# Two attention layers and routed experts on one core: the first set of images is 11 instead of 12, and its tiles stand in the steps from iteration 17's sixth on

## The chip, the core and the metric

The kernel runs on one of the eight cores of a Trainium2 chip. Five engines work side by side, each with an instruction queue of its own that it takes strictly in order: TensorE (PE, with its weight loads as PEld), VectorE (DVE), ScalarE (ACT), GpSimd (POOL) and SyncE (SP, which only issues DMAs here). They wait for each other by semaphores. The metric is the device time of one execution in microseconds (us).

## The reference

The input is 16 images of 16x16 positions with 128 channels. Each is normalized by groups and goes through a windowed attention of 16 heads, is normalized by rows and goes through a second attention of 8 heads over all 256 positions, and then through a mixture of 8 experts, of which each token takes the two with the highest logits:

```
x = x + _L0_conv_ref(_gn(x), ...)             # 8x8 windows, 16 heads of 32, softmax with a position bias
t = x as tokens (4096 rows of 128)
t = t + _L1_attn_ref(_ln_t(t), ...)           # 8 heads of 16 over the 256 tokens of an image
u = _ln_t(t)
logits = u @ router_w.T + router_b
topk_val, topk_idx = jax.lax.top_k(logits, 2)
weights = softmax(topk_val)
h1, h2 = split(u @ fc1_w[e].T + fc1_b[e])     # 256 and 256, for each chosen expert e
y = (silu(h1) * h2) @ fc2_w[e].T + fc2_b[e]   # 128
t = t + sum over the two chosen e of weights[e] * y
```

All of it is float32; some products are split into two float32r parts.

## The kernel before, in words

**The pipeline of images.** Iterations i = -2 to 21 run through one program (`pipeline`, L421), each in eight steps n = 0 to 7. In one iteration nine images stand at nine stages, named X, G, A, M, Bm, T, R, L, K; K is image i-6, L image i-5, R image i-4, T image i-3, Bm image i-2, M image i-1, A image i. A and M are the window attention and the projections of the second; Bm and T are the scores, the exponentials and the heads of the second; R adds and normalizes; L makes the router's logits and choices; K counts them, makes places, and POOL scatters the token rows (`rec`) into lists by expert in HBM (`slots`, L631: four scatters of 128 rows for each image). Every engine has its part of the same step written out in the same order, so what stands ahead in a step on an engine also goes first. The last image is 15: A is done after iteration 15, Bm after 17, T after 18, R after 19, L after 20, K after 21.

**Exponentials.** In each step of Bm and T, PE makes transposed scores of one head into bank pTB (L1564), ACT takes their exponential into `ptb` (L863), and PE may write pTB again only after that. Two steps of eight (n = 0 and n = 4) have the maxima turned through the same bank as well (L1632, then ACT's L884).

**Tiles.** The experts' work is cut into tiles of 256 list rows, 39 at most. A tile goes: SP gathers its 256 rows (`gather`, L495) into `xt`; PE turns them into bank pG (`turn_tokens`, L1436); DVE copies them to `xs` (L1145); ACT copies the expert's weights from `fw` to `ws` (`weights`, L764); PE makes h1 in bank pOA and h2 in bank pSA (`tile_hidden`, L1443); ACT takes silu of h1 (`gate`, L773); DVE multiplies (`gated`, L1153); PE projects into pM (L1455); ACT evicts (L781); PE turns back into pTB (`turn_rows`, L1465); DVE weights the rows (`weighted`, L1175) into `yo`; POOL scatters them to HBM (`rows_depart`, L619, two scatters of 128 rows). At the end the rows are read back by token (`yc`, L563 and L927), added and written out (L568).

**Two sets.** Tiles can be made from the lists of the first SPLIT = 12 images before the others are routed, as far as whole tiles of those are certain: FULL = 17 tiles. Their table is computed by `whole_tiles` on DVE in the iteration in which K is image 11 (iteration 17). The other 22 tiles need the counts of all 16 images (`other_tiles`, iteration 21), and all scatters of all 16 images landed. The table `BESIDE` says in which steps tiles 0 to 14 stand; the rest come after the last iteration, in a loop of their own. In those steps PE does `tile_hidden` ahead of the step's own work and `tile_rest` behind it; ACT, DVE and POOL do their part of the tile at the end of the step.

**What has to be there for tile 0.** `fw` (L548 to L551: 3 MB of expert weights in two DMAs, then two with 4-word and 1-word runs) lies in the memory that q, k and v of the window attention used, so SP issues it behind iteration 16. ACT's `weights(0)` waits for all four of them (`d_fw`). It stands at step 4 of the iteration in which K is image SPLIT, as do `turn_tokens(0)` on PE and `tokens(0)` on DVE. SP issues the first six gathers at the start of that iteration.

**PE's clock.** Where PE has little to do, `keep_awake` (L1414) puts in matmuls into pG that nobody reads, four in each step of iteration 17 and of steps 0 to 4 of iteration 18.

## Time and profile before

| | |
|---|---|
| median of 3 runs | 651.49 us (650.43 to 654.38) |
| the profiled execution | 655.43 us, of which the span is 653.4 us |
| mean granted TensorE clock | 0.96 |
| PE busy | 87% of the span, 6306 matmuls |
| DVE, ACT, POOL busy | 68%, 63%, 60% |
| DMA | 63.07 MB, 97 GB/s on the mean |

All times below count from the span's start. A row of a timeline has start, duration, engine, line, operation, what it writes and reads, and in brackets how long the engine stood idle before it and what ended that. "SPq" and "ACTq" are the queues that issue DMAs. Line numbers are those of the kernel before.

### The profile page before, as it was taken

The page shows a single profiled execution, that of the slowest core. Times are in us where ns is not written, and L with a number is a line of the kernel's source. Part 1 is how long each engine was busy: PE and PEld are TensorE (multiplying, and loading weights), DVE is VectorE, ACT ScalarE, POOL GpSimd, SP SyncE. Part 2 cuts the span into 40 slices and gives each one's busy share as a digit, 9 for nine tenths or more (in the row PEclk, how much of TensorE's full clock was granted, in tenths as well). Part 3 has the DMA queues.
Part 4 walks back from the last instruction along what each step waited for, and adds up shares of the span by engine and source line. Part 5 has one row for each costly group of instructions (what it writes and reads, how often), then busy time and mean ns, then how long its engine had stood idle before and what let it go on. Part 6 is the DMA issues. An engine that isn't in the chain of part 4 may idle for free.

```text
span 653.4 us, 18074 instructions
## 1 busy us (share of the span) xinstructions
PE 567.7 (87%) x6306; PEld 465.0 (71%) x6306; DVE 442.1 (68%) x1327; ACT 409.7 (63%) x915; POOL 390.8 (60%) x502
## 2 busy tenths in 40 slices
PE   3777889999998999999999989998887989899970
PEld 3666677777777777777878768776665877788850
DVE  4534687688787887877867778786563758466573
ACT  2453677777876878778767676854445655466630
POOL 5657655545555766766757675574253587766661
PEclk9787999999999999999979898999899999999995
DMA  7320223314224233242341413222462222333375
GB/s 206 87 105 1 56 89 105 82 64 120 57 76 129 49 117 79 80 132 53 105 119 34 135 38 117 62 96 61 97 201 75 70 83 73 95 87 91 109 250 177
DMA packets 54510, 63.07 MB, mean 97 GB/s; under 512 B 12978, under 2 KB 47794, under 8 KB 53906
## 3 DMA queue, kind: packets, MB, share of 16 engines
q1 hardware_dynamic: 48870, 50.64, 28.1%
q0 software_dynamic: 4544, 9.38, 4.3%
q10 hardware_dynamic: 1008, 1.90, 0.9%
q8 instruction: 52, 0.85, 0.6%
q14 instruction: 36, 0.29, 0.1%
HBM read 35.74 MB, written 28.64 MB: 99 GB/s over the span
## 4 chain that ended last, share of the span: by engine, by line
PE 40%; DVE 17%; issue 13%; POOL 12%; ACT 7%; DMA 6%; SPq 5%; ACTq 1%; POOLq 0%; DVEq 0%
PE pOA L1443 3%; POOL ysl L619 3%; PE pSA L1443 3%; DMA q<-qst 3%; POOL pa L701 3%; PE pOA L1605 3%; PE pTB L1564 3%; PE pM L1455 3%; PE pG L1414 3%; PE pM L1623 2%; PE pSA L1553 2%; ACT ptb L863 2%; DVE mxb L1287 2%; DVE mxa L1326 2%; PE pOB L1582 2%
## 5 line engine op out<-in xcount | busy, mean ns | idle before, releaser
L701 POOL TENSOR_TENSOR pa<-pa,mxa 128x512 f32<-128x512 f32 x64 | 66.8, 1044 | 83.1 <-DVE mxa L1326 82.9
L863 ACT ACTIVATE ptb<-pTB 128x512 f32<-128x512 f32 x128 | 76.6, 598 | 49.8 <-PE pTB L1564 49.7
L709 POOL TENSOR_TENSOR pa<-pa,rca 128x512 f32<-128x512 f32 x64 | 66.9, 1045 | 59.9 <-DVE rca L1346 58.3
L619 POOL DMA_INDIRECT ysl<-yo,dst x78 | 75.5, 968 | 43.7 <-DVE yo L1175 24.9
L1336 DVE TENSOR_REDUCE sma<-pa 128x8 f32<-128x512 f32 x64 | 43.9, 685 | 54.4 <-ACT pa L859 54.4
L631 POOL DMA_INDIRECT slots<-rec,slot x64 | 64.8, 1012 | 15.4 <-issue 14.1
L891 ACT ACTIVATE pta<-pTA 128x512 f32<-128x512 f32 x64 | 38.9, 609 | 38.8 <-PE pTA L1646 37.9
L859 ACT ACTIVATE pa<-pa 128x512 f32<-128x512 f32 x64 | 40.5, 633 | 27.3 <-POOL pa L701 27.2
L1287 DVE TENSOR_REDUCE mxb<-pSB 128x2 fp32r<-128x512 f32 x64 | 43.8, 684 | 20.1 <-PE pSB L1529 19.4
L1564 PE MATMUL pTB<-q,kbd 100*128 100x256 f32 x256 | 55.5, 299 | 0.8 <-ACT ptb L863 0.8
L1287 DVE TENSOR_REDUCE mxb<-pSA 128x2 fp32r<-128x512 f32 x64 | 43.9, 686 | 12.1 <-PE pSA L1529 11.5
L822 ACT ACTIVATE v<-pG 64x256 f32<-64x256 f32 x120 | 45.4, 379 | 10.0 <-PE pG L1408 8.5
L1605 PEld LDWEIGHTS pOA<-pta,v 128*64 128x64 f32 x1024 | 35.6, 139 | 18.6 <-issue 12.1
L1443 PE MATMUL pOA<-xs,ws 128*128 128x256 f32 x156 | 41.0, 385 | 9.1 <-issue 4.2
L1564 PEld LDWEIGHTS pTB<-q,kbd 100*128 100x128 f32 x256 | 43.4, 194 | 6.8 <-issue 1.8
L1646 PE MATMUL pTA<-ident,pa 128*128 128x128 f32 x256 | 41.7, 287 | 7.2 <-POOL pa L709 7.1
L1605 PE MATMUL pOA<-pta,v 128*64 128x64 f32 x1024 | 44.5, 230 | 2.0 <-ACT pta L891 1.5
L1145 DVE COPY xs<-pG 128x256 f32<-128x256 f32 x39 | 16.5, 423 | 43.3 <-PE pG L1436 42.1
L1406 PE MATMUL pG<-xnh,w0h 128*128 128x256 f32 x120 | 38.9, 324 | 5.0 <-ACT v L822 3.1
L1326 DVE TENSOR_REDUCE mxa<-pa 128x8 f32<-128x512 f32 x64 | 43.0, 672 | 0.0
L1455 PE MATMUL pM<-act,ws 128*128 128x256 f32 x156 | 40.2, 380 | 0.4 <-ACT yt L781 0.4
L1553 PEld LDWEIGHTS pSA<-k,q 32*64 32x64 f32 x1024 | 32.9, 135 | 10.7 <-issue 10.7
(254 smaller groups left out, 1687.3 us busy)
## 6 DMA issues: line engine op xcount, KB each, us to landing
slots<-sel_dram SPq DMA_DIRECT2D x16, 1040.0 KB
kbd<-kst SPq DMA_DIRECT2D x128, 48.0 KB, 2.2
q<-qst SPq DMA_DIRECT2D x64, 96.0 KB, 2.2
xt<-slots SPq DMA_DIRECT2D x39, 130.0 KB, 2.2
yc<-ysl SPq DMA_DIRECT2D x12, 256.0 KB, 4.3
xch<-x_ch_dram SPq DMA_DIRECT2D x4, 512.0 KB, 6.8
xt<-x_tok_dram SPq DMA_DIRECT2D x16, 128.0 KB, 2.3
xch<-t SPq DMA_DIRECT2D x16, 128.0 KB
```

Source lines behind the costliest of these rows:

```text
L619: pool.indirect_dma_start(ysl, bass.IndirectOffsetOnAxis(ap=dst[:, t % YB, n:n + 1], axis=0), yo[:, t % YB, n, :], None).then_inc(y_dma[t ...
L631: pool.indirect_dma_start(slots, bass.IndirectOffsetOnAxis(ap=slot[:, J.j % RBUFS, k, s:s + 1], axis=0), rec[:, J.j % RBUFS, s, k, :], Non ...
L701: pool.tensor_tensor(pa[:, u, :, :], pa[:, u, :, :], mxa[:, u % 2, :].unsqueeze(2).to_broadcast([128, 8, WIN]), ALU.subtract).then_inc(sa_ ...
L709: pool.tensor_tensor(pa[:, u, :, :], pa[:, u, :, :], rca[:, b, :].unsqueeze(2).to_broadcast([128, 8, WIN]), ALU.mult).then_inc(sa_nrm, 1)
L863: a.activation(ptb[:, h % PTBUFS, :, :], pTB[:, :].rearrange("p (a b) -> p a b", a=2), ACT.Exp).then_inc(st_exp, 1)
L1287: v.tensor_reduce(mxb[:, Bm.par, n // QUAD, n % 2, r:r + 2], bank[:, :].rearrange("p (a k) -> p a k", a=2), AX.X, ALU.max, negate=True).th ...
L1326: v.tensor_reduce(mxa[:, b, :], pa[:, u, :, :], AX.X, ALU.max).then_inc(sa_max, 1)
L1443: mm = pe.matmul(bank[:, c * TS:(c + 1) * TS], ws[:, t % STG, w], xs[:, t % 2, :], start=True, stop=True)
L1455: mm = pe.matmul(pM[:, 0:TS], ws[:, t % STG, w], act[:, t % 2, c, :], start=(c == 0), stop=(c == 1))
L1553: mm = pe.matmul(bank[WIN * w:WIN * w + WIN, (pr * NCH + c) * WIN:(pr * NCH + c + 1) * WIN], q0[D0 * r:D0 * r + D0, A.par, c, t:t + WIN], ...
L1564: mm = pe.matmul(pTB[:, kc * TOK:(kc + 1) * TOK], kbd1[J.par][0:MROW + QUAD, h // 2, h % 2, kc * 128:(kc + 1) * 128], q1[0:MROW + QUAD, J. ...
L1605: mm = pe.matmul(pOA[WIN * jj:WIN * jj + WIN, w * WIN:(w + 1) * WIN], v0[:, J.par, w, jj, u, :, :].rearrange("p a d -> p (a d)"), pta[:, u ...
```

## The change

SPLIT becomes 11, so FULL is 15, and 24 tiles come from all images instead of 22. The table of the first set is made one iteration earlier (16), tile 0's preparation stands at step 4 of iteration 17, and `BESIDE` puts twelve tiles into the steps of iterations 17 (two), 18 (four), 19 (three), 20 (two) and 21 (one); 27 come after. The first four tiles stand where exponentials are still made, so their silu is made as 0.5h(1 + tanh(0.5h)), by four activations and one more DVE operation. The last image's scores of heads 4 to 7 use bank pSB alone, since pSA belongs to the tiles by then, and rows are turned in the second half of pG instead of pTB. `keep_awake` stays in steps 0 to 4 of iteration 17 alone. `rec` is written by DVE directly, which leaves POOL one copy instead of two, and for the last three images the three small operations of POOL (`mine`, `both`, the copies) are DVE's. The last part of `other_tiles` follows tile 13, and the outputs are read back in five groups ahead of the end and three at the end (six and two before).

```diff
--- before.py
+++ after.py
-SPLIT = 12
+SPLIT = 11
+LATE = B - 3
...
-WT = 4 * 128 + 2 * C + 5
+WT = 4 * 128 + 2 * C + 7
...
-IN_STEPS = 15
+IN_STEPS = 12
+BY_TANH = 4
 GATHER_AWAKE = 12
-BESIDE = {18: (5, 6, 7), 19: (0, 2, 4, 6), 20: (0, 2, 4, 6), 21: (0, 2, 4, 6)}
+BESIDE = {17: (5, 7), 18: (1, 3, 5, 7), 19: (1, 4, 6), 20: (1, 4), 21: (0,)}
...
+        def score_bank(J, n):
+            return pSB if n % 2 == 0 or (J.j == B - 1 and n >= QUAD) else pSA
...
@@ the SP queue, behind the last step @@
             rows_landed(sp, OLD)
             for g in OLD_GROUPS:
                 for k in range(2):
-                    sp.dma_start(yc[:, k, g, :].rearrange("p (s c) -> p s c", c=C), ysl_v[k, g]).then_inc(y_in[g // 2], 16)
-                if g % 2 == 1 and OLD + XB + g // 2 < NT:
-                    gather(OLD + XB + g // 2)
+                    sp.dma_start(yc[:, k, g, :].rearrange("p (s c) -> p s c", c=C), ysl_v[k, g]).then_inc(y_in[landing(g)[0]], 16)
+                if OLD + XB + g < NT:
+                    gather(OLD + XB + g)
...
@@ GpSimd: three kinds of small work leave it for the last images @@
-                    if n == 3 and K is not None:
+                    if n == 3 and K is not None and K.j < LATE - 1:
                         pool.wait_ge(q_place, K.j + 1)
...
-                    if n == 6 and L is not None:
+                    if n == 6 and L is not None and L.j < LATE:
                         pool.wait_ge(q_top, L.j * 3 + 3)
...
-                    if n == 7 and L is not None:
-                        for k in range(2):
-                            pool.tensor_copy(rec[:, L.j % RBUFS, :, k, 0:C], tn2[:, L.par, :, :])
+                    if n == 7 and L is not None and L.j < LATE:
+                        pool.tensor_copy(rec[:, L.j % RBUFS, :, 1, 0:C], rec[:, L.j % RBUFS, :, 0, 0:C])
...
@@ ScalarE, gate(t) @@
-                wait(a, e_gat, t - 1)
+                wait(a, e_gat, t if t < BY_TANH else t - 1)
+                if t < BY_TANH:
+                    for c in range(2):
+                        piece, bias = pOA[:, c * TS:(c + 1) * TS], ws[:, t % STG, WT - 7 + c:WT - 6 + c]
+                        a.activation(lin[:, c, :], piece, ACT.Identity, bias=bias, scale=0.5)
+                        last = a.activation(sil[:, t % 2, c, :], piece, ACT.Tanh, bias=bias, scale=0.5)
+                    last.then_inc(e_sil, 1)
+                    return
...
                         a.wait_ge(d_fw, 64)
+                        a.activation(fw[:, :, WT - 7:WT - 5], fw[:, :, WT - 5:WT - 3], ACT.Copy, scale=0.5).then_inc(c_act, 1)
+                        a.wait_ge(c_act, HALF_B)
                         weights(0)
                         weights(1)
...
@@ VectorE, gated(t) and weighted(t) @@
+                if t < BY_TANH:
+                    v.scalar_tensor_tensor(sil[:, t % 2, :, :], sil[:, t % 2, :, :], 1.0, lin[:, :, :],
+                                           ALU.add, ALU.mult).then_inc(e_lin, 1)
+                    v.wait_ge(e_lin, t + 1)
...
-                v.tensor_tensor(yo[:, t % YB, :, :], pTB[:, 0:TS].rearrange("p (s c) -> p s c", s=NS),
+                v.tensor_tensor(yo[:, t % YB, :, :], pG[:, TS:2 * TS].rearrange("p (s c) -> p s c", s=NS),
...
+                    if K is not None and K.j >= LATE - 1 and n == 3:
+                        v.wait_ge(q_place, K.j + 1)
...
+                    if L is not None and L.j >= LATE and n == 6:
+                        v.wait_ge(q_top, L.j * 3 + 3)
...
+                    if L is not None and L.j >= LATE and n == 7:
+                        v.wait_ge(r_tn, L.j + 1)
+                        v.tensor_copy(rec[:, L.j % RBUFS, :, 1, 0:C], rec[:, L.j % RBUFS, :, 0, 0:C])
...
+                if t == FULL - 2:
+                    other_tiles(7)
...
@@ TensorE @@
             def tile_rest(t):
 
+                if 0 <= t - 2:
+                    turn_rows(t - 2)
                 if t + 1 < NT and t + 1 != FULL:
                     turn_tokens(t + 1)
                 if 0 <= t - 1 < NT:
                     projected(t - 1)
-                if 0 <= t - 2:
-                    turn_rows(t - 2)
...
-                    elif A is None and T is not None and not beside(i, n):
+                    elif A is None and T is not None and K.j == SPLIT and n < 5:
                         keep_awake(pG, 4)
```

The order of the instructions moves at three places that the prediction speaks of. PE, iteration 17, end of step 4 and start of step 5, before (pSB and pSA the scores, pTB the transposed scores and maxima):

```order
L1632 MATMUL pTB<-identr,mxb 100x128 [waits st_exp,sb_max]
L1632 MATMUL pTB<-identr,mxb 100x128
L1414 MATMUL pG<-w0h 128x512 x4
L1529 MATMUL pSA<-kbd_1,q 128x512 [waits sb_max]
L1537 MATMUL pSB<-ident,tn 128x128 [waits sb_max,r_tn]
```

and of the change:

```order
L1676 MATMUL pTB<-identr,mxb 100x128 [waits st_exp,sb_max]
L1676 MATMUL pTB<-identr,mxb 100x128
L1480 MATMUL pG<-ident,xt 128x128 [waits x_dma0]
L1480 MATMUL pG<-ident,xt 128x128
L1487 MATMUL pOA<-xs,ws 128x256 [waits e_w,t_cnt,e_x,sb_max,oa_ev]
L1487 MATMUL pOA<-xs,ws 128x256
L1487 MATMUL pSA<-xs,ws 128x256 x2
L1573 MATMUL pSB<-kbd_1,q 128x512 [waits sb_max]
L1581 MATMUL pSB<-ident,rec 128x128 [waits sb_max,r_tn]
```

Tile 0's turn and its first matmuls stand ahead of the scores of step 5 now, with waits for the gather (`x_dma0`) and for the weights (`e_w`).

ACT at the same place of the change, from the exponentials up to step 4 on (`rhalf` and `t2f` are the rows' normalization; before, the copies into `ws` stand at step 4 of iteration 18, behind all exponentials):

```order
L882 ACTIVATE ptb<-pTB 128x512 [waits ob_mm,st_mm] x4
L903 ACTIVATE q<-pTB 4x512 [waits mt_mm]
L926 ACTIVATE fw<-fw 128x8x2 [waits kq_dma1_3,kq_dma1_2,d_fw,kq_dma1_1,kq_dma1_0]
L775 TENSOR_LOAD t_exp [waits t_dexp,c_act]
...
L776 ACTIVATE ws<-fw 128x775
...
L872 ACTIVATE rhalf<-rdel 128x2 [waits q_w2,q_d]
L882 ACTIVATE ptb<-pTB 128x512 [waits ob_mm,st_mm]
L900 ACTIVATE t2f<-pSB 128x256 [waits r_lg,r_T]
L787 ACTIVATE lin<-pOA,ws 128x256 [waits e_h1,e_w]
```

The wait for `d_fw` has moved ahead of the exponential of step 5.

POOL from iteration 19's root (`rs`, step 3) to the last scatter into the lists, before (the row of 56 holds the drain too):

```order
L678 TENSOR_TENSOR rs<-rs,half 128x2
L682 TENSOR_TENSOR mine<-chose,place 128x32
L619 DMA ysl<-yo,dst 18176x128 x2
L631 DMA slots<-rec,slot 33024x130 x2
L688 TENSOR_TENSOR both<-chose 128x16
...
L682 TENSOR_TENSOR mine<-chose,place 128x32
L631 DMA slots<-rec,slot 33024x130 x2
L619 DMA ysl<-yo,dst 18176x128 x2
L631 DMA slots<-rec,slot 33024x130 x4
L619 DMA ysl<-yo,dst 18176x128 x56
```

and of the change, whole:

```order
L691 TENSOR_TENSOR rs<-rs,half 128x2
L632 DMA ysl<-yo,dst 18176x128 x2
L644 DMA slots<-rec,slot 33024x130 x4
L632 DMA ysl<-yo,dst 18176x128 x6
L644 DMA slots<-rec,slot 33024x130 x2
L632 DMA ysl<-yo,dst 18176x128 x2
L644 DMA slots<-rec,slot 33024x130 x6
L632 DMA ysl<-yo,dst 18176x128 x60
```

Ahead of the last list scatter POOL has 18 tile scatters and 12 list scatters before, 10 and 12 in the change, and no small operations between them.

## Rows read from the trace of the kernel before

**Rows 1.** Chain of waits in order of time: start, us, engine, what, line.

```profile
557.14 2.36 DMA slots<-rec,slot
560.38 2.18 DMA xt<-slots
563.77 1.10 PE pOA L1443 x4
567.04 0.87 PE pOA L1443 x4
...
612.52 0.87 PE pOA L1443 x4
```

**Rows 2.** Timeline of POOL, iterations 19 to 21.

```profile
515.78 0.73 POOL L678 TENSOR_TENSOR rs<-rs,half 128x2 f32<-128x2 f32 x1
...
517.36 1.13 POOL L619 DMA_INDIRECT ysl<-yo,dst  x1 [0.62 <-issue]
...
557.14 0.96 POOL L631 DMA_INDIRECT slots<-rec,slot  x1 [0.30 <-issue]
```

**Rows 3.** Timeline of SP's DMA queue, iterations 16 to 18.

```profile
470.03 0.62 SPq L548 DMA_DIRECT2D fw<-f_dram  x1
...
477.50 3.59 SPq L551 DMA_DIRECT2D fw<-f2b_dram  x1
481.13 3.10 SPq L523 DMA_DIRECT2D xch<-t  x1
...
496.38 0.55 SPq L523 DMA_DIRECT2D xch<-t  x1
```

**Rows 4.** Stretches: width, PE, PEld, DVE, ACT, POOL busy; PEclk, DMA share, GB/s.

```profile
478.00:480.00 2.00, 1.90 (x11) 1.59 (x11) 1.13 (x6) 0.80 (x2) 1.32 (x2) 1.00 1.09 352
482.00:483.00 1.00, 1.00 (x10) 0.91 (x8) 0.45 (x1) 0.21 (x1) 0.69 (x2) 1.00 0.52 30
```

**Rows 5.** Timeline of PE, step 5 of iteration 17 to tile 0.

```profile
478.30 1.14 PE L1414 MATMUL pG<-w0h 128*128 128x512 f32 x4
479.28 0.39 PE L1529 MATMUL pSA<-kbd,q 96*128 96x512 f32 x1
...
479.65 0.48 PE L1564 MATMUL pTB<-q,kbd 100*128 100x256 f32 x2
...
494.96 0.38 PE L1436 MATMUL pG<-ident,xt 128*128 128x128 f32 x2
497.32 1.10 PE L1443 MATMUL pOA<-xs,ws 128*128 128x256 f32 x4 [1.99 <-ACT ws L764]
...
508.86 1.03 PE L1443 MATMUL pOA<-xs,ws 128*128 128x256 f32 x4
```

**Rows 6.** Timeline of ACT, iteration 18.

```profile
495.15 0.60 ACT L863 ACTIVATE ptb<-pTB 128x512 f32<-128x512 f32 x1 [1.77 <-PE pTB L1564]
496.22 1.58 ACT L764 ACTIVATE ws<-fw 128x773 f32 x2 [0.47 <-issue]
...
501.24 0.84 ACT L773 ACTIVATE sil<-pOA,ws 128x256 f32<-128x256 f32 x2
```

**Rows 7.** Timeline: a tile's product, the start of the second set, the end.

```profile
502.19 0.88 DVE L1153 SCALAR_TENSOR_TENSOR act<-pSA,ws,sil 128x256 f32<-128x256 f32 x2 [0.85 <-ACT sil L773]
...
562.00 0.17 DVE L1163 COPY dst<-xt 128x2 uint32<-128x2 uint32 x1 [4.10 <-DMA ysl<-yo,dst]
...
627.82 0.44 PE L1436 MATMUL pG<-ident,xt 128*128 128x128 f32 x2 [1.42 <-DMA xt<-slots]
...
642.63 1.79 ACTq L927 DMA_DIRECT2D yc<-ysl  x4
...
650.00 0.69 DVE L1199 TENSOR_TENSOR yc<-yc 128x512 f32<-128x512 f32 x1
```

**Rows 8.** Stretches as in Rows 4: the clock behind an idle spell.

```profile
466.00:468.00 2.00, 1.22 (x8) 1.01 (x9) 1.05 (x4) 0.82 (x2) 0.00 (x0) 1.00 0.50 100
468.00:470.00 2.00, 2.00 (x7) 1.59 (x7) 0.00 (x0) 1.12 (x3) 0.00 (x0) 0.52 0.51 100
```

More of the change, by code:

```diff
@@ L354, in hybrid_kernel @@
         c_act, c_dve = sem("c_act"), sem("c_dve")
-        W0H, WVH, W1S, W1H, BQ = range(1, 6)
+        W0H, WVH, W1S, W1H, BQ, HALF_B = range(1, 7)
         W0L, WVL, BIAS, W1L = range(1, 5)
@@ L431, in hybrid_kernel, with landing @@
         OLD_GROUPS, NEW_GROUPS = range(0, SPLIT * TOK // GRP), range(SPLIT * TOK // GRP, NGRP)
+        def landing(g):
+            old, new = OLD_GROUPS.stop, NEW_GROUPS.start + 2
+            return (0, 64) if g < 2 else (1, 32 * (old - 2)) if g < old else (2, 64) if g < new else (3, 32 * (NGRP - new))
+        def score_bank(J, n):
+            return pSB if n % 2 == 0 or (J.j == B - 1 and n >= QUAD) else pSA
         def slots_cleared(J):
@@ L602, in departures @@
                     return {5: [(K, sk) for sk in one[:2]], 6: [(K, sk) for sk in one[2:]]}.get(n, [])
-                before = {2: one[:1], 3: one[1:3], 4: one[3:]}.get(n, ()) if K.j > 0 and K.j not in (SPLIT, B - 3) else ()
-                at_once = {6: one[:2], 7: one[2:]}.get(n, ()) if left == 3 or K.j == SPLIT - 1 else ()
+                before = {2: one[:1], 3: one[1:3], 4: one[3:]}.get(n, ()) if K.j > 0 and K.j not in (SPLIT, SPLIT + 1, B - 3) else ()
+                at_once = {6: one[:2], 7: one[2:]}.get(n, ()) if left == 3 or K.j in (SPLIT - 1, SPLIT) else ()
                 return [(image(K.j - 1), sk) for sk in before] + [(K, sk) for sk in at_once]
@@ L1281, in iteration @@
                     if Bm is not None:
-                        bank = (pSB, pSA)[n % 2]
+                        bank = score_bank(Bm, n)
                         v.wait_ge(sb_mm, Bm.j * BU + (n + 1))
@@ L1303, in iteration @@
                     if R is not None and n == 4:
-                        wait(v, r_two, R.j - 1)
+                        wait(v, slot_dma[R.j % RBUFS], R.j // RBUFS * 64)
                         v.wait_ge(r_pow, R.j + 1)
                         for s in range(2):
-                            last = v.tensor_scalar(tn2[:, R.par, s, :], t2[:, s, :],
+                            last = v.tensor_scalar(rec[:, R.j % RBUFS, s, 0, 0:C], t2[:, s, :],
                                                    mv2[:, s, 0:1], rs2[:, s:s + 1], ALU.subtract, ALU.mult)
@@ L1377, in iteration @@
                         tile(t)
-                    if K is not None and K.j == B - 1 and n > 0:
+                    if L is not None and L.j >= LATE and n == 7:
+                        v.wait_ge(r_tn, L.j + 1)
+                        v.tensor_copy(rec[:, L.j % RBUFS, :, 1, 0:C], rec[:, L.j % RBUFS, :, 0, 0:C])
+                        v.tensor_copy(rec[:, L.j % RBUFS, :, :, C + 1].bitcast(u32),
+                                      tokid[:, L.j * 2:L.j * 2 + 2, :]).then_inc(r_two, 1)
+                    if K is not None and K.j == B - 1 and 0 < n < 7:
                         other_tiles(n)
@@ L1391, in _ @@
                 tile(t)
+                if t == FULL - 2:
+                    other_tiles(7)
                 if t == FULL - 1:
                     tokens(FULL)
-                if OLD + 5 <= t < OLD + 9:
+                if OLD + 5 <= t < OLD + 11:
                     g = (t - OLD - 5) // 2
                     (add_input, add_second)[(t - OLD - 5) % 2](g)
-            for g in range(2, NGRP):
+            for g in range(3, NGRP):
                 add_input(g)
@@ L1428, in count @@
                 pe.wait_ge(t_tot, s + 1)
-                pe.matmul((pOA, pSB)[s][:, 0:E], ones[:, :], total[:, :], start=True, stop=True).then_inc(t_mm, 1)
+                pe.matmul((pG, pSB)[s][:, 0:E], ones[:, :], total[:, :], start=True, stop=True).then_inc(t_mm, 1)
             def turn_tokens(t):
@@ L1523, in iteration @@
                             pe.wait_ge(kq_dma[Bm.par][n // 2], Bm.half * 48 + 48)
-                        wait(pe, sb_max, Bm.j * BU + (n - 1))
+                        wait(pe, sb_max, Bm.j * BU + (n if Bm.j == B - 1 and n > QUAD else n - 1))
                         if A is not None and n % 2 == 1:
@@ L1528, in iteration @@
                             pe.wait_ge(r_f, R.j + 1)
-                        pe.matmul((pSB, pSA)[n % 2][:, :], q1[0:MROW, Bm.par, n // 2, n % 2 * 128:(n % 2 + 1) * 128],
+                        pe.matmul(score_bank(Bm, n)[:, :], q1[0:MROW, Bm.par, n // 2, n % 2 * 128:(n % 2 + 1) * 128],
                                   kbd1[Bm.par][0:MROW, n // 2, :, :].rearrange("p a k -> p (a k)"), start=True, stop=True)\
@@ L1534, in iteration @@
                         if Bm is not None:
-                            pe.wait_ge(sb_max, Bm.j * BU + n)
+                            pe.wait_ge(sb_max, Bm.j * BU + (n + 1 if Bm.j == B - 1 else n))
                         for s in range(2):
-                            mm = pe.transpose(pSB[:, s * 128:(s + 1) * 128], tn2[:, R.par, s, :], ident[:, :])
+                            mm = pe.transpose(pSB[:, s * 128:(s + 1) * 128], rec[:, R.j % RBUFS, s, 0, 0:C], ident[:, :])
                         mm.then_inc(r_T, 1)
```

32 lines of the change are left out of this document (20 added, 12 removed).

## The prediction, made before the changed kernel was run

> **What bounds the kernel now.** I read the chain of waits first. It says that 22 tiles of the second set run at the end without a gap: tile 17's first matmuls start at 563.77, tile 18's at 567.04, and the fifteen tiles up to 612.52 take (612.52 - 567.04) / 15 = 3.03 us each [rows 1]. This pace is PE's own work. What starts them is the gather at 560.38, which waits for the last list scatter, started by POOL at 557.14, 3.24 us earlier [rows 1]. So the end is set by two things: when POOL is through with the last image's scatters, and how many tiles stand behind it.
>
> Next, POOL's timeline. From iteration 19's root at 515.78 to the scatter at 557.14 it has 30 indirect DMAs, the first at 517.36 [rows 2]. One takes 0.96 us with 0.30 between two, 1.26 in all; 29 such intervals would be 36.5 us, and with the small operations between them they took 39.8. POOL is the bound there; the eight tiles in these steps cost nothing more. In iterations 17 and 18 it is not: there PE's row of four `keep_awake` matmuls (0.98 us until the next matmul begins, 478.30 to 479.28) is a third to a half of every step [rows 5]. The eight steps from 478.30 to 494.96 take 16.66 us, a pair 4.17.
>
> The profiled execution took 655.43, which is 3.94 above the median. I make the sum in its frame and take 3.94 off.
>
> **Tile 0 comes too early for its weights.** In the change ACT's wait for all four loads of `fw` stands ahead of step 5 of iteration 17, and PE's turn of tile 0, which waits for a gather, ahead of the same step's scores. Everything of step 5 queues behind both. When do they end? SP issues the loads from 470.03, the last at 477.50 (3.59); its next DMA, a plain one at 481.13, took 3.10 us where the same one takes 0.55 elsewhere [rows 3]. So the queue is full until 484.23. The stretches agree: 352 GB/s at 478 to 480, but at 482 to 483 only 30 GB/s with a DMA share of 0.52, which are the loads of 4-word and 1-word runs [rows 4]. The gather is queued behind that. Estimate: 484.23, 2.18 for a gather [rows 1], 0.38 for the turn [rows 5], 0.42 for the copy (half of a product's 0.88 [rows 7], the same 128x256) give 487.2; ACT's first copy into `ws` (half of 1.58 [rows 6]) ends earlier, near 485.5. The step would have begun at 478.30, so I take a **stand of 8.75 us**. Low bound 6: the loads land at 482 and the gather is no later than them. High bound 10: the gather lands a microsecond later.
>
> The Trainium skill, page "DMA: Bandwidth & Descriptors", section "Queues, rings and completion order", states that each engine takes the descriptors of a ring in their order. By that the gather can start no earlier than the end of `fw`; were it otherwise, the weights alone would end the stand, an estimated 1.5 us sooner. The 3.10 us of the DMA at 481.13 [rows 3] speak for the rule.
>
> **Four pairs of steps with a tile and exponentials.** Tiles 0 to 3 stand in steps 17:5 to 18:3, one in each pair. What a pair loses: two times `keep_awake`, 2.0 us. What it gains: 3.03 us of PE's work, so PE alone would need 4.17 - 2.0 + 3.03 = 5.2. But there is a longer ring through three engines. Four activations of 0.42 (half of the 0.84 for two [rows 6]) are 1.68; then DVE's added operation of 128x512 (0.69 for the nearest of that size [rows 7]) and the products, 0.88 [rows 7]; only then is bank pSA free and the next tile's second half may be made, 0.87 (as long as a tile's first matmuls in the row at 567.04 [rows 1]); behind it on PE the step's scores, 0.39, and the transposed scores, 0.48 [rows 5]; then ACT's exponential, 0.60 [rows 6], behind which the next gate stands. Sum 5.59. I take 5.6, so four pairs cost 4 x (5.6 - 4.17) = **+5.7 us**. Low bound: PE's own 5.2, or +4.1. High bound: 6.6, half a microsecond more at each of two handovers, or +9.7.
>
> **The rest of iteration 18.** Before, from 494.96 to tile 3's start at 508.86, three tiles and PE's wait of 1.99 for the weights [rows 5] stand there; now two tiles. That is at most 3.03 + 1.99 = 5.0 saved. I take **-4**, since the change of activation table from exponentials to silu still falls into these steps; bounds -5 and -1.
>
> So iteration 19 comes D = 8.75 + 5.7 - 4 = **10.5 us** late (bounds 5 and 18).
>
> **POOL's list.** For the last images the three small kinds of work are DVE's, and of the tile scatters only ten instead of eighteen stand ahead of the last list scatter: 22 indirect DMAs. From the root: 515.78 + 0.73 + 0.30 is 516.8, plus 21 x 1.26 = 26.5, plus the 3.24 to the gather: 546.5 + D = **557.0, or 3.4 earlier than before**. DVE's additional operations lie beside POOL's queue; DVE is at 68% on the mean.
>
> **The second set.** It has two tiles more: 2 x 3.03 = **+6.1**. The destination rows of the first tile of it wait on DVE for a scatter of rows to land, as at 562.00 after 4.10 us of waiting [rows 7]; with 27 tiles behind the steps, more scatters stand in POOL's queue there: between 0 and +1.7, I take **+0.9**. Turning tokens and rows in one bank closes a ring tokens, product, projection, rows; I put it at PE's pace, and at **+0.7** for the whole (0 to 1.4, the upper end 24 x 0.06). At the end the wait of 1.42 for a gather at 627.82 goes, and three groups instead of two are read back, 1.79 for the reads of a pair of groups [rows 7]: **0**, bounds -1.5 and +1.8. `rec` written directly and the earlier table on DVE (iteration 16) lie beside PE's work: 0, at most +1.
>
> **Sum:** 655.4 - 3.4 + 6.1 + 0.9 + 0.7 = 659.7 in the profiled frame, **656 us** as a median. That is 0.7% above 651.49. About 1% (6.5 us, so 645.0 to 658.0) is what a measurement of this kernel can tell from no change.
>
> **Rivals.**
> 1. Slower: PE's clock falls behind the stand and in the sparse steps. For it: at 466 to 468 PE was busy 1.22 of 2.00 us, and at 468 to 470 the granted clock was 0.52, that is, the 1.2 GHz level [rows 8]; without `keep_awake` PE is idle during the stand. Against it: a tile brings more of PE's work than the `keep_awake` of two steps. Price: in the ring 0.87 + 0.39 + 0.48 = 1.74 us are PE's, and at half the clock they are 3.48; over four pairs +7.0, so 663. It decides if the granted clock stays near 0.5 from 487 to 510. The Trainium skill, page "TensorE: Matmul & The Clock Gate", section "HAM oscillation — how this bites in real kernels", tells of a kernel whose pauses between bursts cost it the clock again and again; this rule speaks against taking `keep_awake` out, and by it this rival would be the likelier.
> 2. Slower: POOL's shorter list is no longer the bound between 19:3 and 21:3, but PE and DVE are. The tiles in steps 19:0 and 19:2 took 515.78 - 508.86 = 6.9, or 3.5 each; five tiles now would be 17.3, with eleven steps without a tile of about 1.1 each (half a pair without `keep_awake`) 29.3. That is 2.8 more than POOL's 26.5: 659.
> 3. Faster: the stand is short. If `fw` and the gather land by 480, as the 352 GB/s at 478 to 480 would allow for the large part alone, the stand is about 2 us and PE never idles long; with pairs of 5.2 and -5, D is 1. Then the gather comes 12.9 earlier, and with 6.1 for two tiles, no added pace and the end's 1.5 saved the sum is -8.3: 643. It decides below a stand of 3 us. Against it stands the 3.10 us at 481.13 [rows 3].
> 4. The stand is there and all small terms fall well (D = 7): 652, which is no change.
>
> **Chances.** The forecast with its own bounds (651 to 661), 0.45; rival 1, 0.18; rival 2, 0.12; rival 3, 0.13; rival 4, 0.12. Faster than 645.0 is rival 3 and a little of rival 4, 0.14. Slower than 658.0 is rival 1, most of rival 2 and a third of the forecast, 0.43. The rest, 0.43, is within 1%. The range: 644 leaves out most of rival 3, 665 the upper bounds of D with rival 1.
>
> **What the changed profile would show.** The stand: ACT idle until about 485 ahead of its copy into `ws`, PE idle from about 478.5 to 486.5 ahead of the turn of tile 0, its first matmuls near 487. Pairs: the first matmuls of tiles 0 to 3 some 5.6 apart. POOL: the last list scatter about 27.5 behind iteration 19's root, and without long idle times between its DMAs; where idle times of over 2 us stand there, rival 2 holds. Second set: its first matmuls at about 560.5 to 561.5, 24 tiles at 3.03 to 3.1. I am wrong if the stand is under 5 us, if a pair takes PE's 5.2 or less, or if the last scatters wait for something else than POOL.

## The result, and the profile after

The changed kernel takes 672.68 us (median of 10 runs, 667.73 to 674.97); the kernel before took 652.75 in the runs beside it. The ratio is 1.0298, 95% interval 1.0261 to 1.0335: 3% **slower**. The forecast was 656 with a range up to 665, so it is wrong, on the side of rivals 1 and 2.

The profile page of the changed kernel, its span and its engines' busy times:

```profile
span 679.0 us, 18002 instructions
PE 580.6 (86%) x6272; PEld 472.6 (70%) x6272; DVE 447.2 (66%) x1346; ACT 411.1 (61%) x924; POOL 381.5 (56%) x473
PEclk9787999999998999999978969889878898999995
```

This execution took 680.79, longer than all ten runs above, and counts as a slow one, so what its trace alone shows can't stand for the median. It is 7.8 us late already at the change's first step (486.1 against 478.3 [rows 5]): between 64 us and that step, 25 of its stretches of 2 us have a granted clock under 0.95, against 14 in the kernel before. In the traces of the experiments that have the same code up to there, the step begins between 474.2 (b2_gaps_half, 2 such stretches) and 488.5 (a2_late0, 30). So all stages are counted from that step here, and set beside the trace of a4_rows_ptb, an experiment whose code is the change's up to iteration 19's root.

PE's timeline from iteration 17's sixth step on (start, us, engine, line, operation, in brackets the idle time before and what ended it):

```profile
485.95 0.36 PE L1676 MATMUL pTB<-identr,mxb 128*100 128x128 f32 x2 [0.78 <-ACT ptb L882]
493.33 0.69 PE L1480 MATMUL pG<-ident,xt 128*128 128x128 f32 x2 [7.02 <-DMA xt<-slots]
494.62 2.04 PE L1487 MATMUL pOA<-xs,ws 128*128 128x256 f32 x4 [0.61 <-DVE xs L1166]
...
503.63 0.66 PE L1703 MATMUL pOB<-ident,ot 128*128 128x128 f32 x4 [1.79 <-ACT ot L850]
504.12 1.24 PE L1487 MATMUL pOA<-xs,ws 128*128 128x256 f32 x4
...
511.74 0.57 PE L1676 MATMUL pTB<-identr,mxb 128*100 128x128 f32 x2 [2.08 <-ACT ptb L882]
512.11 2.02 PE L1487 MATMUL pOA<-xs,ws 128*128 128x256 f32 x4
...
518.02 1.06 PE L1487 MATMUL pOA<-xs,ws 128*128 128x256 f32 x4
...
523.49 1.03 PE L1487 MATMUL pOA<-xs,ws 128*128 128x256 f32 x4
```

The stand is there: PE waits 7.02 us for the gather and tile 0 begins 8.5 us after the step would have. Then come four pairs of 9.5, 8.0, 5.9 and 5.5 us; before, a pair took 4.17 [rows 5]. The first matmuls of tiles 0 and 2 last 2.04 and 2.02 instead of 1.03: they run at half the clock. The stretches of 2 us say so (the column ahead of the last two is the granted clock):

```profile
488.00:490.00 2.00, 0.00 (x0) 0.00 (x0) 0.00 (x0) 0.00 (x0) 0.00 (x0) 0.50 1.14 300
...
496.00:498.00 2.00, 2.00 (x7) 1.58 (x5) 0.00 (x0) 0.00 (x0) 0.00 (x0) 0.51 0.44 113
...
506.00:508.00 2.00, 2.00 (x8) 1.71 (x7) 0.47 (x1) 0.04 (x1) 0.00 (x0) 0.50 0.10 33
```

In the trace of a4_rows_ptb PE does the same work, but the clock is low in the first pair alone:

```profile
485.58 2.05 PE L1493 MATMUL pOA<-xs,ws 128*128 128x256 f32 x4 [0.74 <-ACT ws L780]
...
495.87 1.03 PE L1493 MATMUL pOA<-xs,ws 128*128 128x256 f32 x4
...
502.06 0.36 PE L1686 MATMUL pTB<-identr,mxb 128*100 128x128 f32 x2 [2.28 <-ACT ptb L886]
502.26 1.08 PE L1493 MATMUL pOA<-xs,ws 128*128 128x256 f32 x4
```

Its pairs take 10.3, 6.4, 4.5 and 5.5, and the third is 4.5 in every other trace with this code; the 5.9 of the change's trace is its own.

POOL's list and the second set, from the timelines of POOL, SP and PE:

```profile
543.50 0.73 POOL L691 TENSOR_TENSOR rs<-rs,half 128x2 f32<-128x2 f32 x1 [3.07 <-DVE rs L1383]
571.49 0.95 POOL L644 DMA_INDIRECT slots<-rec,slot  x1 [0.30 <-issue]
574.73 10.43 SPq L508 DMA_DIRECT2D xt<-slots  x5
576.37 2.84 PE L1766 MATMUL pOB<-ones 128*128 128x128 f32 x24
580.00 1.10 PE L1487 MATMUL pOA<-xs,ws 128*128 128x256 f32 x4 [0.57 <-issue]
```

POOL goes as forecast: 28.0 us from the root to the last list scatter (27.5 forecast, 41.4 before [rows 2]), and 3.24 from there to the gather. All stages, in us; "rows in pTB" and "gaps filled" are the experiments a4_rows_ptb and b1_gaps below:

| from | to | before | forecast | after | rows in pTB | gaps filled |
|---|---|---|---|---|---|---|
| step 17:5 | tile 0 | | 8.75 | 8.5 | 7.8 | 8.7 |
| tile 0 | tile 4 (18:5) | | 22.4 | 28.9 | 26.6 | 24.3 |
| tile 4 | root of iteration 19 | | 16.9 | 20.0 | 18.3 | 18.3 |
| (17:5 | root, together) | 37.5 | 48.0 | 57.4 | 52.7 | 51.4 |
| root | last list scatter | 41.4 | 27.5 | 28.0 | 28.2 | 28.2 |
| that scatter | second set's first tile | 6.6 | 7.5 | 8.5 | 7.8 | 7.9 |
| first tile | last tile (21 or 23 steps) | 65.4 | 70.4 | 72.8 | 70.7 | 72.8 |
| last tile | end of the span | 24.2 | 25.8 | 26.2 | 25.7 | 25.8 |
| sum | | 175.1 | 179.2 | 192.9 | 185.2 | 186.1 |

(The forecast gave one sum for the last two stages; 70.4 is 23 steps of 3.03 and the 0.7.) Of the 13.7 us by which the forecast falls short of the change's trace, 6.5 lie in the pairs, 3.1 in the rest of iteration 18, 2.4 in the second set's pace, and 1.0 at its start. In a4_rows_ptb the pairs exceed the forecast by 4.2 and the rest of iteration 18 by 1.4. Between the medians 656 and 672.7 lie 16.7, and the traces don't place all of it: no trace of the change at its median exists, and where its step 17:5 begins differs by more than most stages (the median of before, too, moved by 1.3 with more runs).

### The profile page after: what moved, and what is told of

Read it like the earlier page. It is cut to its first block and busy times, and to the rows that moved or that the text cites. A ratio compares the mean times of both kernels' runs of the same rounds, so it can differ in the third digit from the quotient of the medians.

```text
span 679.0 us, 18002 instructions
## 1 busy us (share of the span) xinstructions
PE 580.6 (86%) x6272; PEld 472.6 (70%) x6272; DVE 447.2 (66%) x1346; ACT 411.1 (61%) x924; POOL 381.5 (56%) x473
## 5 line engine op out<-in xcount | busy, mean ns | idle before, releaser
L1608 PE MATMUL pTB<-q,kbd 100*128 100x256 f32 x256 | 57.8, 309 | 0.8 <-ACT ptb L882 0.8
L1317 DVE TENSOR_REDUCE mxb<-pSA 128x2 fp32r<-128x512 f32 x62 | 42.5, 686 | 12.2 <-PE pSA L1573 11.6
L1608 PEld LDWEIGHTS pTB<-q,kbd 100*128 100x128 f32 x256 | 44.9, 200 | 6.6 <-issue 1.6
L1487 PE MATMUL pSA<-xs,ws 128*128 128x256 f32 x156 | 46.5, 424 | 2.2 <-DVE act L1178 2.1
L1487 PE MATMUL pOA<-xs,ws 128*128 128x256 f32 x156 | 43.5, 404 | 4.4 <-issue 3.8
L800 ACT ACTIVATE yt<-pM,ws 128x256 f32<-128x256 f32 x39 | 18.5, 474 | 40.9 <-PE pM L1499 40.8
```

Of the source, the lines that this page charges most:

```text
L1317: v.tensor_reduce(mxb[:, Bm.par, n // QUAD, n % 2, r:r + 2], bank[:, :].rearrange("p (a k) -> p a k", a=2), AX.X, ALU.max, negate=True).th ...
L1487: mm = pe.matmul(bank[:, c * TS:(c + 1) * TS], ws[:, t % STG, w], xs[:, t % 2, :], start=True, stop=True)
L1608: mm = pe.matmul(pTB[:, kc * TOK:(kc + 1) * TOK], kbd1[J.par][0:MROW + QUAD, h // 2, h % 2, kc * 128:(kc + 1) * 128], q1[0:MROW + QUAD, J. ...
```

## The experiments

Times are medians, a ratio is to the kernel before in the same set of runs.

**1. The clock in the stand and behind it.**

a1_filler:

```diff
                     if K is not None and K.j == SPLIT and n == 4:
+                        keep_awake(pG, 28)
                         turn_tokens(0)
```

> The change, and 28 matmuls of 128x512 into pG that nobody reads (7.0 us at the full clock) on PE ahead of its wait for tile 0's gather. The stand stays. Clock theory (PE idles in the stand, its clock falls to the 1.2 GHz level, and tiles 0 and 1 then run at it: 9.5 and 8.0 us to the next tile): with PE busy in the stand the granted clock stays at 1.0 from the wait to tile 2, and the first two pairs come down to the 5.6 to 5.9 of the later two: 6 us less, about 666.5. Ring theory (the pairs are long because gate, products, scores and exponentials follow each other through three engines): less than 1.5 us is gained, about 672.

Measured: 667.2, ratio 1.0155 (1.0052 to 1.0257). The granted clock is 1.00 in every stretch from 476 to 492, and tile 0's pair takes 8.27 us. But then PE waits for ACT, and the clock is low where the second pair begins (0.71 from 492 to 494, 0.50 to 496); that pair takes 7.66:

```profile
492.78 1.11 PE L1703 MATMUL pOB<-ident,ot 128*128 128x128 f32 x4 [1.80 <-ACT ot L850]
493.69 1.91 PE L1487 MATMUL pOA<-xs,ws 128*128 128x256 f32 x4
```

So the clock is a part, and one filler only moves the place where it falls.

b1_gaps (the same in the other places where PE waits):

```diff
+                        keep_awake(pG, 28)          # ahead of tile 0's turn
...
+                            keep_awake(pTA, 8)      # step 6 of iterations 17 and 18, step 0 of 18
```

> The change with matmuls that nobody reads in four places where PE waits: 28 of 128x512 ahead of tile 0's gather, and 8 each (2 us) into pTA at step 6 of iterations 17 and 18 and step 0 of iteration 18. Clock theory: the granted clock stays at 1.0 from 478 to 520 and tiles 0 to 3 take about 8.3, 6.4, 4.5 and 5.5 us (the shortest seen for each in runs where that pair was at the full clock), 24.7 in all instead of 26.6 to 28.9; tile 4 to 5 some 7 to 8. The kernel then takes about 665 to 667. Ring theory: the gaps' matmuls lie in the ring themselves where they last longer than the wait, and the pairs are no shorter than 26.6.

Measured: 670.7, ratio 1.0226 (1.0169 to 1.0283). The stretches of 2 us in its trace have a granted clock of 1.00 in all rows from 486 to 522, as here:

```profile
494.00:496.00 2.00, 2.00 (x9) 1.57 (x9) 0.00 (x0) 0.77 (x2) 0.00 (x0) 1.00 0.51 127
...
506.00:508.00 2.00, 1.59 (x7) 0.97 (x6) 1.54 (x4) 1.90 (x4) 0.00 (x0) 1.00 0.00 0
```

The pairs take 7.9, 6.5, 4.5 and 5.5, together 24.3, near the 24.7 of the clock theory. That is 4.6 us less than the 28.9 of the change's trace, but 2.3 less than the 26.6 of a4_rows_ptb, where only the first pair runs at the low clock. So the clock's share differs between executions, 2.3 to 4.6 us here. The median fell by 2.0: the trace of this run, too, begins step 17:5 late (485.2), and the medians scatter by several us for what comes ahead. The share of the clock rests on the traces, not on the median.

**2. What the pairs are made of.**

a5_shift:

```diff
-                    for t in beside(i, n):
+                    for t in behind(i, n):      # tiles 0 to 4: one step later
                         tile(t)
```

(in ACT's and DVE's part)

> The change, with ACT's and DVE's part of tiles 0 to 4 (gate, eviction, copy of weights; products, copies) at the end of the step behind the one in which PE has the tile, so that the next step's copy of the heads and exponential go first. Queue theory (a pair takes 6.4 to 8.3 us even at the full clock because PE's next step waits for an exponential or a copy that stands behind 3 us of the tile's work on ACT): PE's waits of 1.8 to 2.3 us ahead of tiles 1, 2 and 5 go, tile 4 starts 20 to 22 us behind tile 0 (26.6 before) and tile 5 some 6 behind tile 4 (8.1): 6 us less, about 665. Ring theory of the prediction (gate, products, second half, scores, exponential, whatever stands between them): the ring keeps its length, no change, 670 to 673. Clock theory alone: no change either.

Measured: 683.56, ratio 1.0511 (1.0416 to 1.0605): slower by far, so the gain that the queue theory forecast does not come. Tile 4 starts 35.9 us behind tile 0, where 20 to 22 were expected. The wait for the heads' copy ahead of tile 1 is gone; PE now waits for the gate itself, ahead of each tile, and the first and third tile run at half the clock:

```profile
502.32 2.05 PE L1492 MATMUL pOA<-xs,ws 128*128 128x256 f32 x4 [2.73 <-ACT sil L793]
...
512.05 1.10 PE L1492 MATMUL pOA<-xs,ws 128*128 128x256 f32 x4 [2.23 <-ACT sil L793]
...
519.96 1.10 PE L1492 MATMUL pOA<-xs,ws 128*128 128x256 f32 x4 [2.24 <-ACT sil L793]
```

So the wait is closed both ways: with the gate first, the next step's copy or exponential waits for it and PE for that; with the gate behind, the next tile waits. That the queue behind the gate makes the pairs long is not refuted by this run; only the remedy is.

b2_gaps_half (b1_gaps with two of a gate's four activations left out):

```diff
+                        if t == 0:
                             a.activation(lin[:, c, :], piece, ACT.Identity, bias=bias, scale=0.5)
```

> As the run with matmuls in four places, and two of the four activations of a gate left out in tiles 1 to 3 (ACT's linear half; the output of these tiles is not the reference's). If the gate of 1.4 to 1.7 us lies whole in the ring that sets the pairs (ring theory): each pair behind one of these tiles is 0.7 us shorter, tile 1 to tile 4 about 2.1 us shorter than in that run. If PE's own work sets the pairs: no change.

Measured: 666.39, ratio 1.0189 (1.0128 to 1.0251). Pairs 7.85, 6.02, 4.46 and 5.13 against 7.87, 6.46, 4.48 and 5.47: the two pairs in which DVE or ACT is waited for gain 0.44 and 0.34, the third nothing. Only 0.8 of the 2.1 us that the ring theory expected came. The third pair does not answer to the gate at all, and in the others the gate is one of several links.

Which links the prediction left out is seen in the first pair of b1_gaps, at the full clock, in ACT's and PE's timelines:

```profile
498.50 0.48 ACT L787 ACTIVATE lin<-pOA,ws 128x256 f32<-128x256 f32 x1
...
499.93 0.89 ACT L776 ACTIVATE ws<-fw 128x775 f32 x1
500.67 0.63 ACT L850 ACTIVATE ot<-pOB 128x512 f32<-128x512 f32 x1
501.35 0.66 PE L1711 MATMUL pOB<-ident,ot 128*128 128x128 f32 x4
501.85 1.03 PE L1487 MATMUL pOA<-xs,ws 128*128 128x256 f32 x4
```

Behind the gate stand a copy of weights and the copy of the heads, and PE's next step turns what that copy makes. Ahead of it PE had waited 0.88 us for DVE's maximum, since the scores and the rows of that step now share pSB:

```profile
497.05 0.41 PE L1581 MATMUL pSB<-ident,rec 128*128 128x128 f32 x2 [0.88 <-DVE mxb L1317]
```

**3. The stand, and the place of the first tiles.**

a6_fb:

```diff
+            sp.dma_start(fb5[:, :, :], f1b.rearrange("p (e k) -> p e k", e=E)).then_inc(d_fb, 16)   # at the start
...
-                    sp.dma_start(fw[:, :, WT - 5:WT - 1], f1b.rearrange("p (e k) -> p e k", e=E)).then_inc(d_fw, 16)
-                    sp.dma_start(fw[:, :, WT - 1], f2b.rearrange("e c -> c e"), allow_slow_non_contiguous=True)\
```

> The change, with the experts' biases loaded at the start in one contiguous transfer into a tile of their own, so that behind iteration 16 only the two large loads are issued; each copy of weights is followed by a second small copy on ACT (0.2 us). If the loads of 4-word and 1-word runs make the last part of the stand: fw and the first gather land 3 us earlier, tile 0 starts 4.5 to 5 us behind its step's turn instead of 7.8 to 8.5, about 669. If the volume of the two large loads sets it: less than 1 us, 671 to 673.

Measured: 674.25, ratio 1.0355 (1.0267 to 1.0443). Tile 0 starts 8.1 us behind its step's beginning, as without the edit. The second large load, issued at 468.55, lands 11.9 us later, at 480.5 (11.1 us in a4_rows_ptb, where the last short load lands 0.7 behind it), and PE's turn of tile 0 waits for the gather until 480.97. In stretches of its trace, with the six gathers beside the loads:

```profile
472.00:474.00 2.00, 1.84 (x15) 1.24 (x7) 0.84 (x7) 0.13 (x1) 0.26 (x2) 1.00 1.05 410
...
480.00:482.00 2.00, 0.69 (x2) 0.29 (x2) 0.30 (x1) 0.32 (x1) 0.00 (x0) 0.50 0.96 242
```

```profile
480.97 0.69 PE L1484 MATMUL pG<-ident,xt 128*128 128x128 f32 x2 [6.00 <-DMA xt<-slots]
```

So the prediction had the stand's length right and its reason wrong: the short runs add at most some 0.7 us, and the 3 MB make the rest. The stand also depends on when the step comes: in a5_shift it came 9.3 us behind the first load's issue instead of 6.9 to 7.0, and the stand was 6.4 us.

a2_late0:

```diff
-BESIDE = {17: (5, 7), 18: (1, 3, 5, 7), 19: (1, 4, 6), 20: (1, 4), 21: (0,)}
+BESIDE = {18: (1, 3, 5, 7), 19: (0, 2, 4, 6), 20: (0, 3, 6), 21: (0,)}
-                    if K is not None and K.j == SPLIT and n == 4:
+                    if K is not None and K.j == SPLIT + 1 and n == 0:
```

> The change, with tile 0's preparation at step 0 of iteration 18 instead of step 4 of iteration 17, so that twelve tiles stand at 18:1,3,5,7, 19:0,2,4,6, 20:0,3,6 and 21:0; keep_awake stays up to 18:0, and only tiles 0 and 1 are made with tanh. Stand theory (the loads of fw are not there when the change asks for them): no engine waits for fw or for the first gather, the 8.4 us of the stand and the slow pairs behind it are gone (about -14), while about six more tile scatters stand ahead of POOL's last list scatter (6 x 1.26 = +7.6): about 666. Rival (the time goes in the pairs of tiles with exponentials and in POOL, wherever the first tile stands): 670 or more.

Measured: 664.77, ratio 1.0166 (1.0084 to 1.0249). From step 17:5 to iteration 19's root 42.7 us (52.7 in a4_rows_ptb, 57.4 in the change), from there to the last list scatter 31.5 instead of 28.0. Of the stand a wait of 2.97 for the first copy of weights is left, and POOL takes back 3.5, less than the 7.6 expected; PE's row ahead of tile 0:

```profile
501.54 1.51 PE L1487 MATMUL pOA<-xs,ws 128*128 128x256 f32 x4 [2.97 <-ACT ws L776]
```

a7_late_shift_ptb (a2_late0, a5_shift's edit for three tiles, and a4_rows_ptb's):

> Three edits together: tile 0 prepared at 18:0 (twelve tiles at 18:1,3,5,7, 19:0,2,4,6, 20:0,3,6, 21:0), ACT's and DVE's part of the first three tiles one step later, and rows behind the steps turned in pTB. If the three costs add up (664.8 with the first alone, 3.4 of pace, some 4 of queueing): about 657. If the queueing is hidden by POOL's longer list there: 661.

Measured: 665.86, ratio 1.0202 (1.0118 to 1.0286). It did not add up: the first pairs take 7.4, 9.8 and 7.8, against 5.9, 5.3 and 8.0 in a2_late0. As in a5_shift, PE waits for the later gate (2.24 ahead of tiles 1 and 2), and both of these tiles run at half the clock (2.05 us).

b4_s11_at18:

```diff
+BESIDE = {18: (5, 6, 7), 19: (0, 2, 4, 6), 20: (0, 2, 4, 6), 21: (0,)}
+BY_TANH = 0
```

(tile 0's preparation at 18:4, `keep_awake` as before, rows in pTB)

> A first set of 11 images, but tile 0 prepared at 18:4 and twelve tiles at the steps of before (18:5,6,7, 19:0,2,4,6, 20:0,2,4,6, 21:0), all with silu's own table, rows in pTB behind the projection, keep_awake as before; the second set of 24 tiles, DVE's rec and small operations and the table in iteration 16 stay. If the place of the first tiles costs what the change loses: iteration 19's root stands as before, POOL has some 6 tile scatters and 2.5 us of small operations less ahead of its last list scatter (-10), two more tiles stand behind it (+6.1), so 648 to 650. If something behind the root other than POOL sets the start of the second set: 654 to 657. If the small changes cost time in the iterations ahead: 658 or more.

Measured: 657.05, ratio 1.0034 (0.9996 to 1.0073): no difference that can be measured. With the first tiles where they were, the smaller set and the small changes together cost 0.7% at most. The traces let the set itself stand at nothing: from step 17:5 this run takes 176.9 us, and a8_s12_ptb, the same small changes with 12 images, 177.2. This run's trace has 38.3 us to the root (37.5 before), 33.8 to the last list scatter (41.4), 8.5 to the second set's first tile (6.6), 70.5 and 25.8: what POOL's shorter list gives, 7.5, goes into the two tiles more, the start and the end. Ahead of that start PE stands still while DVE makes the table of the second set (a row of it is at 547.61, and only then come the tokens of PE's next tile), and then runs at half the clock and through the filler; DVE's and PE's timelines:

```profile
547.61 0.18 DVE L1144 TENSOR_SCALAR t_row<-first_row 128x24 int32<-128x24 f32 x1
547.70 0.42 DVE L1170 COPY xs<-pG 128x256 f32<-128x256 f32 x1
548.22 1.90 PE L1491 MATMUL pOA<-xs,ws 128*128 128x256 f32 x4 [4.19 <-issue]
...
555.82 2.84 PE L1772 MATMUL pOB<-ones 128*128 128x128 f32 x24
558.50 0.38 PE L1484 MATMUL pG<-ident,xt 128*128 128x128 f32 x2
```

c1_s11_nofill (b4_s11_at18 without that filler):

```diff
-                    for _ in range(GATHER_AWAKE):
-                        pe.matmul(pOB[:, 0:128], ones[:, :], ones[:, :], start=True, stop=True)
```

> The run with a first set of 11 images and tile 0 at 18:5, without the twelve filler matmuls on PE ahead of the second set's first turn. In that run they stood from 555.8 to 558.5 while the gather, issued at 554.1, must have landed by about 556.4. If they delay the second set: its first tile starts 2 us sooner behind the gather's issue (5.3 before, 3.3 now), about 655. If the gather or DVE's table is what it waits for: no change, 657; if the clock falls without them: later by 1 us.

Measured: 660.4, ratio 1.0123 (1.0071 to 1.0174): no better, and by the ratios likely a little worse. The second set's first tile starts 4.4 us behind the gather's issue instead of 5.3, and then runs at half the clock, 4.8 us to the next tile instead of 3.1:

```profile
561.00 2.01 PE L1491 MATMUL pOA<-xs,ws 128*128 128x256 f32 x4 [0.56 <-issue]
562.80 1.85 PE L1491 MATMUL pSA<-xs,ws 128*128 128x256 f32 x4
```

In these two traces the filler costs 0.9 and gives back 1.7, which is less than the 3.3 between the medians; the other 1.6 of this trace's loss lie ahead of iteration 19's root, where the code is the same.

**4. The pace of the second set, and the small changes.**

a4_rows_ptb:

```diff
+            return pTB[:, 0:TS] if t >= IN_STEPS - 2 else pG[:, TS:2 * TS]
...
+                if t >= IN_STEPS:
+                    turn_rows(t - 2)        # behind the projection
```

> The change, with the rows of the tiles behind the steps turned in bank pTB again, behind the projection as before; the twelve tiles in the steps keep pG. If the bank and the order make the 3.17 us of a tile in the second set (3.03 before): 3.03 again, 24 x 0.14 = 3.4 us less, about 669. If the pace has another cause (the clock, DVE's load): no change, 672 to 673.

Measured: 666.66, ratio 1.0228 (1.0143 to 1.0314). A tile takes 3.03 us again, 3.17 in the change, and the stage from the second set's first to its last tile 70.7 instead of 72.8. With the rows turned ahead of the tokens, DVE's copy of the tokens, and behind it the products, come later. In the change the second half starts right at their end (612.21); DVE's and PE's timelines of the change:

```profile
611.33 0.88 DVE L1178 SCALAR_TENSOR_TENSOR act<-pSA,ws,sil 128x256 f32<-128x256 f32 x2
612.26 1.13 PE L1487 MATMUL pSA<-xs,ws 128*128 128x256 f32 x4
```

With the rows in pTB the products end 0.24 us ahead of it, and PE does not wait for them:

```profile
605.88 0.88 DVE L1182 SCALAR_TENSOR_TENSOR act<-pSA,ws,sil 128x256 f32<-128x256 f32 x2
607.00 1.03 PE L1493 MATMUL pSA<-xs,ws 128*128 128x256 f32 x4
```

Bank and order were moved together here; which of them does it was not told apart, as the old order in the same bank would let PE write it while DVE reads.

a3_split12 (the change with the set, the steps, silu and `keep_awake` of before) and a8_s12_ptb (the same with rows in pTB):

```diff
-SPLIT = 11
+SPLIT = 12
-BY_TANH = 4
+BY_TANH = 0
-BESIDE = {17: (5, 7), 18: (1, 3, 5, 7), 19: (1, 4, 6), 20: (1, 4), 21: (0,)}
+BESIDE = {18: (5, 6, 7), 19: (0, 2, 4, 6), 20: (0, 2, 4, 6), 21: (0, 2, 4, 6)}
```

> The change with the first set of 12 images again, tile 0's preparation at 18:4, fifteen tiles at the steps of before and keep_awake as before, silu by its own table; what stays of the change is rec written by DVE, the small operations of POOL on DVE for the last images, the rows turned in pG ahead of the tokens and the last part of the second table behind a tile. If the set and the place of its tiles cost the time: 652 to 655 (POOL's list 3 us shorter, the second set's 22 tiles 0.14 us slower each, +3). If the small changes cost it: 660 or more, and iteration 17's sixth step begins some 8 us later than before here too.

> The first set of 12 images and the steps of before, as in the run with 12 images, and all rows turned in pTB behind the projection; what stays of the change is rec written by DVE, POOL's small operations on DVE for the last images and the last part of the second table behind a tile. If the bank cost the 22 tiles 0.14 us each: 3 us less than with rows in pG, and since nothing else is left that costs time: 650 to 653, like before or 1 us below it. If DVE's added operations cost something: 655.

Measured: 658.86 (two runs of 653.4 and 654.0, two of 663.7 and 664.9; before 654.49), which settles nothing, and 659.78, ratio 1.0126 (1.0055 to 1.0197). Both traces, of 652.2 and 652.0 us, are no longer than that of before, and the second set's first to last tile takes 67.9 and 65.4: the bank's 2.5 us are there in the traces and not in the medians. From step 17:5 the second is at 177.2 against 175.1: 1.8 more to the root, 1.9 less for POOL's list, 0.7 more at the second set's start and 1.5 more at the end. In the first of these stands the wait of 0.88 for DVE's maximum, which the kernel before does not have at its row of 479.51:

```profile
477.02 0.41 PE L1589 MATMUL pSB<-ident,rec 128*128 128x128 f32 x2 [0.88 <-DVE mxb L1321]
```

That the small changes cost something is likely by the ratio; that these stages are all of it is not shown.

**5. Whether it adds up.**

c2_all (b1_gaps, a4_rows_ptb and c1_s11_nofill's edit on the change):

> The change with three edits: matmuls in PE's four waits (clock), rows behind the steps in pTB (pace) and no filler ahead of the second set's first turn. What stays is the stand, the pairs at the full clock and the two tiles more. If these account for the distance to the forecast (3.3 of pace, 3 of clock, 2.2 of filler): about 664; if they do not add up, because one hides the other: 667 or more.

Measured: 668.16, ratio 1.0201 (1.0132 to 1.0270), a miss. Its trace takes 183.0 us from step 17:5 on, 3.8 above the forecast's 179.2. That is 9.9 less than the change's trace, but 2.2 less than that of a4_rows_ptb, and its median is 4.5 below the change's. In c2_all the trace begins step 17:5 at 485.6. So the stages do not account for the medians, and what the executions without a trace do ahead of that step can't be seen.

## Why the prediction was wrong

- **What bounds the kernel**: right. POOL's list and the number of tiles behind it set the end, and 28.0 us (27.5 forecast) is POOL's list in the change.
- **The stand**: 8.75 forecast (its own terms add up to 8.9), 8.5 measured and 7.8 in a4_rows_ptb, but the number was luck in part: without the loads of short runs, which were to fill its last part, it is as long (a6_fb). The Trainium skill, page "DMA: Bandwidth & Descriptors", section "Queues, rings and completion order", was cited for the gather's place behind `fw`. The traces agree: PE's last wait is for the gather (7.02 us), and in a6_fb a gather issued right behind the large loads, at 470.6, landed 10.4 us later, 0.5 behind them.
- **The four pairs**: this is the step that failed, +5.7 forecast and +12.2 measured in the change's trace (28.9 against 16.7), +9.9 in a4_rows_ptb (26.6). It failed in two ways. The clock was put at nothing: against the 24.3 of b1_gaps it costs 4.6 us in the change's trace and 2.3 in a4_rows_ptb. That was rival 1, priced at 7.0 and given 0.18. And the ring was followed through one bank (pSA) only, which leaves 1.9 us at the full clock (24.3 against 22.4). In the first pair the way runs over DVE's maximum (pSB now holds scores and rows), the copy of weights and the copy of the heads on ACT, and it takes 7.9; the second, 6.5, waits for an exponential behind the gate, an eviction and the copy of weights. Only the fourth, 5.5, is what the sum of 5.6 described; the third, 4.5, is even below the 5.2 that was taken for PE's own work, so the total hides errors both ways. The rule of the Trainium skill, page "TensorE: Matmul & The Clock Gate", section "HAM oscillation — how this bites in real kernels", that pauses between bursts cost a kernel the clock again and again, spoke for rival 1. For the stand the traces agree: 0.50 from 488 to 498 in and behind 7.02 us without work, and 0.50 from 482 to 494 in a4_rows_ptb. For the shorter waits they agree in some executions only: in the change's trace the clock is low from 505 to 508 behind a wait of 1.79 and again from 512 behind 2.08, while in a4_rows_ptb it stays at 1.00 behind a wait of 2.28.
- **The rest of iteration 18**: -4 forecast, -0.8 in the change (20.0 against 20.8) and -2.5 in a4_rows_ptb and b1_gaps. Tile 4 to tile 5 takes 8.1 us: the activation table, gate, eviction and weights stand ahead of the heads' copy for which PE waits, the same link that was missed in the first pair. ACT's and PE's rows of the change:

```profile
526.96 1.28 ACT L792 ACT_TABLE_LOAD   x1
...
530.46 0.58 ACT L850 ACTIVATE ot<-pOB 128x512 f32<-128x512 f32 x1
531.09 0.66 PE L1703 MATMUL pOB<-ident,ot 128*128 128x128 f32 x4 [2.11 <-ACT ot L850]
```

- **The pace**: +0.7 for the whole was too small; the bank and order cost 2.1 us by the stage (72.8 against 70.7), 0.14 for most of the tiles. The ring tokens, product, second half, which was put at PE's pace, is longer than PE's work.
- **The start of the second set**: +0.9 forecast, +1.9 in the change, +1.2 in a4_rows_ptb. Rival 2, that PE and DVE and not POOL set the last scatters, did not come: POOL's list is 28.0 us long without idle times of over 0.8.
- **Rivals 3 and 4** needed a short stand or a D of 7; D is 19.9 in the change's trace and 15.2 in that of a4_rows_ptb.

The place of the first tiles makes most of the loss: with the same small set and tile 0 at 18:5 (b4_s11_at18) the ratio is 1.0034. That run differs from the change also in the rows' bank, in `keep_awake` and in silu by its own table; with the rows' bank alone moved (a4_rows_ptb) the ratio is 1.0228, so 1.9% go with the place and with the filler and silu that belong to it, which were not told apart. No version here is faster than the kernel before.

## What to carry to other kernels

A step that is moved forward does not fill a slot that looks idle if each of its links, PE to ACT to DVE and back, stands in the queue ahead of what the next step waits for: write down the closed way through every bank and every queue that it crosses, and sum the longest. Matmuls that nobody reads, put in for the clock, are a part of the time budget: whoever takes them out has to look for the waits that then open, in each of those places. And what a shorter list on one engine gives is worth only what the next bound leaves of it: here 13 us from POOL's list went into a stand, slower pairs and two tiles more.

## What the runs showed of the hardware

The granted clock falls to 0.50 in other places of the same code from run to run. With the same code ahead of it, step 17:5 begins at 474.2 us where 2 stretches of 2 us before it have a granted clock under 0.95 (b2_gaps_half), at 477.8 with 8 (a4_rows_ptb), at 485.2 with 23 (b1_gaps) and at 488.5 with 30 (a2_late0). So two executions of one kernel differ by more than most edits here, and a stage is better compared from a common point in the trace. While two loads of 3 MB in all were under way, the DMA engines moved 352 to 410 GB/s with everything beside them (a6_fb, 472 to 478). A gather of 130 KB issued right behind these loads landed after 10.4 us (a6_fb), where those of a4_rows_ptb, issued when the loads were through or nearly so, took 2.4 on the median.
